# Every engine's table of turns drawn up afresh, row by row

## What was changed

All five lists of `TURNS` are written anew. There is no order that repeats from row to row any more: within a row, pieces stand a few places earlier or later than in the row before it. On PE, for instance, `qk` of the next row stands at varying places, mostly ahead of `pt3`, and `t1:0` stands behind the first 18 matmuls on zeros. In VectorE's list, pieces with two tensor operands stand at other places among those with one. On SyncE, most of the `zero` transfers (zeros into `x_slots`) stand later among the weight units. Every piece and what it computes is as before; PSUM banks, their order, and the loops of the expert part are the same. `logits` gets one more wait.

```diff
@@ -50,147 +50,148 @@
 
 TURNS = {
     "PE":
-        "t1:0 idle7:18 qk:0 idle7:8 t1:1 idle7:12 Tq:0 Tk:0 v:0 sc01:0 sc23:0 idle0:3 pt0:0 pt1:0 at0:0 pt2:0 at1:0 pt3:0 "
-        "qk:1 at2:0 at3:0 idle0:5 t2:0 t1:2 idle0:4 wo:0 idle0:8 Tq:1 t3:0 Tk:1 v:1 sc01:1 sc23:1 pt0:1 cv0:0 pt1:1 at0:1 "
-        "cv1:0 cv2:0 pt2:1 at1:1 pt3:1 qk:2 at2:1 at3:1 t2:1 cv3:0 t1:3 wo:1 t4:0 Tq:2 t3:1 Tk:2 v:2 sc01:2 sc23:2 pt0:2 "
...
-        "at3:7 ro:5 ga0:5 t2:7 cv3:6 t1:9 wo:7 dn:4 t4:6 Tq:8 t3:7 Tk:8 px:5 ga1:5 v:8 sc01:8 up0:5 sc23:8 up1:5 pt0:8 "
-        "cv0:7 Th0:5 pt1:8 at0:8 cv1:7 cv2:7 t5:6 pt2:8 Th1:5 at1:8 pt3:8 qk:9 at2:8 at3:8 ro:6 ga0:6 t2:8 cv3:7 t1:10 "
-        "wo:8 dn:5 t4:7 Tq:9 t3:8 Tk:9 px:6 ga1:6 v:9 sc01:9 up0:6 sc23:9 up1:6 pt0:9 cv0:8 Th0:6 pt1:9 at0:9 cv1:8 cv2:8 "
-        "t5:7 pt2:9 Th1:6 at1:9 pt3:9 qk:10 at2:9 at3:9 ro:7 ga0:7 t2:9 cv3:8 t1:11 wo:9 dn:6 t4:8 Tq:10 t3:9 Tk:10 px:7 "
...
+        "idle7:18 t1:0 qk:0 idle7:8 idle7:12 Tq:0 Tk:0 v:0 sc01:0 t1:1 sc23:0 idle0:3 pt0:0 pt1:0 at0:0 pt2:0 qk:1 pt3:0 "
+        "at1:0 at2:0 at3:0 idle0:5 t2:0 idle0:4 wo:0 idle0:8 Tq:1 Tk:1 t3:0 v:1 t1:2 sc01:1 sc23:1 cv0:0 pt0:1 cv1:0 "
+        "pt1:1 pt2:1 at0:1 qk:2 cv2:0 pt3:1 at1:1 at2:1 at3:1 cv3:0 t2:1 wo:1 t1:3 t4:0 Tq:2 Tk:2 t3:1 v:2 sc01:2 sc23:2 "
...
+        "t2:7 ro:5 cv3:6 wo:7 dn:4 t4:6 Tq:8 Tk:8 px:5 t3:7 t1:9 ga1:5 v:8 sc01:8 up0:5 up1:5 sc23:8 pt0:8 cv0:7 pt1:8 "
+        "at0:8 cv1:7 Th0:5 Th1:5 pt2:8 qk:9 cv2:7 pt3:8 at1:8 t5:6 at2:8 at3:8 ga0:6 t2:8 ro:6 cv3:7 wo:8 dn:5 t4:7 Tq:9 "
+        "px:6 t1:10 Tk:9 t3:8 ga1:6 v:9 sc01:9 up0:6 up1:6 sc23:9 pt0:9 cv0:8 at0:9 pt1:9 cv1:8 pt2:9 Th0:6 Th1:6 t5:7 "
+        "qk:10 pt3:9 at1:9 cv2:8 at2:9 at3:9 ro:7 ga0:7 t2:9 cv3:8 t1:11 wo:9 dn:6 Tq:10 t4:8 px:7 Tk:10 t3:9 ga1:7 v:10 "
...
     "ACT":
-        "nm1:0 hi1:0 unit:0 bias:0 unit:1 unit:2 qb:0 nm1:1 unit:3 tq:0 tk:0 cq:0 ck:0 unit:4 hi1:1 vh:0 ex0:0 ex1:0 "
...
+        "nm1:0 unit:0 bias:0 unit:1 hi1:0 qb:0 unit:2 unit:3 tq:0 tk:0 nm1:1 cq:0 ck:0 unit:4 vh:0 hi1:1 ex0:0 ex1:0 "
...
     "DVE":
-        "st1:0 ag1:0 ve1:0 nr1:0 lo1:0 unit:0 bias:0 unit:1 copies:0 st1:1 ag1:1 ve1:1 nr1:1 rc:0 rsum:0 tql:0 tkl:0 "
-        "unit:2 st1:2 unit:3 mx0:0 lo1:1 mx1:0 mx2:0 unit:4 ag1:2 mx3:0 ve1:2 unit:5 nr1:2 rcp:0 on:0 rc:1 lo2:0 rsum:1 "
...
-        "gm2:8 xl:7 sks:8 hl1:6 rcp:9 on:9 rc:10 lo2:9 gm3:8 rsum:10 r1:9 st2:9 tp:7 ag2:9 pk:7 ve2:9 tql:10 s10:7 nr2:9 "
-        "tkl:10 mr:7 mk:7 cg:7 st1:12 lm:7 fin:6 r2:8 pf:7 st3:8 pn:7 ag3:8 pa:7 ve3:8 pm:7 s11:7 mx0:10 lo1:11 mx1:10 "
-        "pp:7 s20:7 pw:7 mx2:10 ky:7 ag1:12 unit:29 nr3:8 s21:7 mx3:10 gm0:9 k8:7 pe:7 unit:30 ve1:12 gm1:9 ix:7 hl0:7 "
...
+        "st1:0 ag1:0 ve1:0 nr1:0 unit:0 bias:0 lo1:0 unit:1 st1:1 ag1:1 ve1:1 nr1:1 copies:0 rc:0 rsum:0 tql:0 tkl:0 "
+        "unit:2 unit:3 mx0:0 lo1:1 mx1:0 st1:2 mx2:0 mx3:0 ag1:2 ve1:2 skip:0 unit:4 unit:5 nr1:2 rcp:0 on:0 rc:1 lo2:0 "
...
+        "hl0:6 gm2:8 lm:6 hl1:6 rcp:9 on:9 rc:10 lo2:9 rsum:10 sks:8 gm3:8 r1:9 tql:10 tkl:10 tp:7 st2:9 pk:7 ag2:9 ve2:9 "
+        "mr:7 mk:7 s10:7 st1:12 nr2:9 fin:6 cg:7 pf:7 pn:7 r2:8 pa:7 pm:7 pp:7 pw:7 ag1:12 st3:8 ag3:8 ve3:8 s11:7 lm:7 "
+        "lo1:11 mx0:10 mx1:10 nr3:8 mx2:10 s20:7 s21:7 mx3:10 ky:7 unit:29 k8:7 gm0:9 gm1:9 pe:7 ve1:12 unit:30 hl0:7 "
...
     "POOL":
-        "rt1:0 const:0 rt1:1 rs:0 rt1:2 rs:1 rt2:0 kv0:0 skip:0 kv1:0 kl0:0 kv2:0 kl1:0 kl2:0 kv3:0 rt1:3 sk1:0 sk2:0 "
-        "kl3:0 rs:2 sko:0 rt2:1 kv0:1 kv1:1 kl0:1 rt3:0 kv2:1 kl1:1 kl2:1 kv3:1 rt1:4 sk1:1 sk2:1 kl3:1 rs:3 sko:1 rt2:2 "
...
-        "pg:4 sk2:6 kl3:6 rs:8 sko:6 sct0:4 sct1:4 rt2:7 sct2:4 sct3:4 kv0:7 kv1:7 kl0:7 rt3:6 kv2:7 kl1:7 kl2:7 kv3:7 "
...
+        "rt1:0 rt1:1 rs:0 rt1:2 rs:1 rt2:0 kv0:0 kv1:0 kl0:0 kv2:0 kl1:0 kv3:0 kl2:0 kl3:0 sk1:0 sk2:0 const:0 rt1:3 rs:2 "
+        "sko:0 rt2:1 kv0:1 kv1:1 kl0:1 sk1:1 rt3:0 kv2:1 kl1:1 kl2:1 kv3:1 sk2:1 rt1:4 kl3:1 rs:3 sko:1 rt2:2 kv0:2 kv1:2 "
...
+        "rs:8 sk2:6 sct0:4 sko:6 sct1:4 sct2:4 sct3:4 rt2:7 kv0:7 kv1:7 kl0:7 rt3:6 kv2:7 rt1:10 kl1:7 kl2:7 sk1:7 sk2:7 "
+        "kv3:7 pg:5 sko:7 sct0:5 sct1:5 kl3:7 rs:9 sct2:5 sct3:5 rt2:8 kv0:8 kv1:8 kl0:8 kv2:8 rt3:7 kl1:8 kl2:8 pg:6 "
...
     "SP":
-        "unit:3 unit:4 zero:0 unit:5 unit:6 unit:7 unit:8 zero:1 x:3 unit:9 unit:10 unit:11 unit:12 zero:2 x:4 unit:13 "
-        "unit:14 unit:15 unit:16 c:2 zero:3 x:5 unit:17 unit:18 c:3 zero:4 x:6 acc:0 unit:19 unit:20 c:4 zero:5 x:7 acc:1 "
...
+        "unit:3 unit:4 unit:5 unit:6 unit:7 unit:8 x:3 unit:9 unit:10 unit:11 unit:12 x:4 c:2 unit:13 unit:14 unit:15 "
+        "zero:0 zero:1 x:5 c:3 zero:2 zero:3 zero:4 zero:5 zero:6 unit:16 unit:17 c:4 unit:18 x:6 unit:19 unit:20 x:7 "
...
@@ -1066,6 +1067,7 @@
             def logits(row):
                 routed.wait(act, row)
                 picked_done.wait(act, row - 2)
+                ex_done.wait(act, row - 2)
                 nc.scalar.activation(lgp[row % 2][:, 0:EXPERTS], bank("ro", row)[:, 0:EXPERTS], ACT.Copy, scale=1.0 / WS)\
                     .then_inc(lg_done.sem, 1)
```

## What the kernel has to compute

```python
x = x + _L0_attn_ref(_layernorm(x), Wq, bq, Wk, bk, Wv, bv, Wo, bo)
x = x + _L0_xattn_ref(_layernorm(x), k, fside_S2_0, ctx_2048, ctx_2048, 8)
x = x + _L0_ffn_ref(_layernorm(x), gate_w, expert_gate_up, expert_down, shared_gate_up, shared_down, shared_gate_vec)

# _L0_xattn_ref
kv = vr[:, :, :, None, :] * x2r[:, :, None, :, :]
y = irfft(rfft(kv, n=2 * L) * k_f)[..., :L] + kv * skip
out = einsum('bhijl,bhil->bhjl', y, x1r)

# _L0_ffn_ref: shared part for all positions, experts by their combine weight
shared = _silu_mul(x @ shared_gate_up.T) @ shared_down.T * sigmoid(x @ shared_gate_vec.T)
acc = acc + _silu_mul(x @ w_gu.T) @ w_d.T * cw[:, None]      # for each of 16 experts
```

## Baseline

| what | value |
|---|---|
| time, median of 3 runs (lowest to highest) | 606.02 us (604.3 to 606.83) |
| time of the profiled execution | 603.87 us |
| its span in the profile | 602.1 us |
| TensorE (PE) busy | 567.4 us (94%) |
| VectorE (DVE) busy | 478.2 us (79%) |
| ScalarE (ACT) busy | 409.3 us (68%) |
| GpSimd (POOL) busy | 387.6 us (64%) |
| PE, DVE, POOL busy from 94 to 385 us | 290.51, 231.97, 237.57 us of 291 |

### Its profile

How to read it: one execution, slowest core, us unless ns; L and a number is a source line. 1 busy time by engine, 2 the same in 40 slices (tenths; PEclk the granted TensorE clock), 3 DMA queues, 4 the chain that set the end, 5 groups by cost and what they waited for, 6 DMA issues and landing times.

```text
span 602.1 us, 18455 instructions
## 1 busy us (share of the span) xinstructions
PE 567.4 (94%) x5887; PEld 464.1 (77%) x5887; DVE 478.2 (79%) x1454; ACT 409.3 (68%) x1060; POOL 387.6 (64%) x419
## 2 busy tenths in 40 slices
PE   7889899999999999999999999997899999999991
PEld 3558679888898888888888889885678878887770
DVE  4658788878878688798877686777688899999993
ACT  4877876878768778787686866843266666666660
POOL 1147768879888787878787887777300355565562
PEclk9999999999999999999999999999999999999997
DMA  7826324243242331424221120111454578888863
GB/s 221 306 81 182 108 90 124 81 133 123 84 139 85 110 116 54 151 89 133 83 96 49 51 88 20 36 45 54 136 146 142 163 226 249 247 245 233 237 187 105
DMA packets 55680, 78.97 MB, mean 131 GB/s; under 512 B 7202, under 2 KB 46370, under 8 KB 55588
## 3 DMA queue, kind: packets, MB, share of 16 engines
q1 hardware_dynamic: 37300, 48.56, 26.3%
q0 software_dynamic: 6912, 18.88, 10.7%
q10 hardware_dynamic: 11376, 10.36, 5.0%
HBM read 44.48 MB, written 33.29 MB: 129 GB/s over the span
## 4 chain that ended last, share of the span: by engine, by line
PE 77%; issue 7%; POOL 6%; DVE 4%; ACT 3%; DMA 2%; POOLq 0%; DVEq 0%; ACTq 0%
PE ps L908 11%; PE ps L787 9%; PE ps L679 7%; PE ps L714 6%; PE ps L610 6%; PE ps L809 5%; PE ps L933 4%; PE ps L734 4%; PE ps L667 4%; PE ps L718 3%; PE ps L922 3%; PE ps L898 3%; POOL kv_lo L1648 2%; PE ps L650 2%; PE ps L640 2%
## 5 line engine op out<-in xcount | busy, mean ns | idle before, releaser
L1648 POOL TENSOR_TENSOR kv_lo<-kv,kv_hi 128x512 f16<-128x512 f32 x64 | 80.9, 1265 | 29.8 <-ACT kv_hi L1050 29.1
L1713 POOL DMA_INDIRECT toeplitz_lo<-y_slots,slots x44 | 42.3, 962 | 78.4 <-DMA y_slots<-kv 59.4
L908 PE MATMUL ps<-w_gate_up_hi,toeplitz_hi 128*128 x316 | 83.7, 313 | 2.2 <-DVE toeplitz_hi L1553 2.1
L1636 POOL TENSOR_TENSOR kv<-ctx_t_sb,v_t 128x512 f32<-128x512 f32 x60 | 64.9, 1090 | 16.0 <-ACT v_t L1040 15.9
L1680 POOL DMA_INDIRECT x_slots<-x_norm,slots x60 | 65.0, 1084 | 15.1 <-issue 14.5
L1020 ACT ACTIVATE probs<-ps,row_neg_max 128x128 f32<-128x128 f32 x256 | 71.5, 391 | 0.3 <-DVE row_neg_max L1223 0.3
L679 PEld LDWEIGHTS ps<-v_ones,probs_t 128*128 128x128 f32 x512 | 62.2, 192 | 2.2
L679 PE MATMUL ps<-v_ones,probs_t 128*128 128x17 f32 x512 | 60.7, 256 | 0.0
L714 PE MATMUL ps<-kv_hi,toeplitz_hi 128*128 128x128 f16 x256 | 56.3, 220 | 1.3 <-POOL kv_lo L1648 0.8
L1608 POOL TENSOR_TENSOR ln_rstd<-ln_var,minus_half 128x1 f32<-128x1 f32 x48 | 30.3, 632 | 40.9 <-DVE ln_var L1178 40.9
L1132 ACT ACTIVATE toeplitz_hi<-ps 128x256 f16<-128x256 f32 x79 | 30.1, 383 | 38.8 <-ACT stage L1151 17.0
(11 more groups left out here) (238 smaller groups left out, 2052.3 us busy)
## 6 DMA issues: line engine op xcount, KB each, us to landing
stage<-in_w_units SPq DMA_DIRECT2D x36, 512.0 KB, 3.8
x_slots<-zeros SPq DMA_DIRECT2D x15, 512.0 KB
toeplitz_hi<-x_slots SPq DMA_DIRECT2D x40, 128.0 KB
y_slots<-stage ACTq DMA_DIRECT2D x40, 128.0 KB
y_slots<-kv ACTq DMA_DIRECT2D x39, 128.0 KB
kv_hi<-x_slots SPq DMA_DIRECT2D x20, 128.0 KB, 2.9
x_slots<-zeros SPq DMA_DIRECT2D x1, 2432.0 KB
kv_lo<-x_slots SPq DMA_DIRECT2D x19, 128.0 KB
```

Source lines behind the costliest of these rows:

```text
L908: last = nc.tensor.matmul(psum[2 + t % 2][:, 0:2 * INTER], bxT[a][t % 2][:, kc, :], egu[b][:, bass.ds(e, 1), kc, :].rearrange("p a n -> p ...
L1636: nc.gpsimd.tensor_tensor(kv[g % 2][:], cs.broadcast_to([P, SIDE, SIDE, SIDE]), vs.broadcast_to([P, SIDE, SIDE, SIDE]), ALU.mult).then_inc ...
L1648: nc.gpsimd.tensor_tensor(flat(kvh[1][g % 2]), kv[g % 2][:].rearrange("p h j i -> p (h j i)"), flat(kvh[0][g % 2]), ALU.subtract).then_inc ...
L1713: pool.indirect_dma_start(out=yg[n][j], out_offset=None, in_=ybuf[0:(last_tile(row, j) + 1) * P], in_offset=bass.IndirectOffsetOnAxis(ap=s ...
```

## Forecast, written ahead of the run

It took the steady rows as bound by PE, so the change could only win what PE loses: 606 - 4 (steady rows) - 1 (winding down) - 1 (opening) = 600, rounded up to 601 us for overlap; 592 to 610, 8 chances in 10.

## On the chip

New time over old: 1.0588, so slower.

With the new tables the kernel takes 640.73 us (639.14 to 643.5, 4 runs) against 605.23 us before (604.3 to 606.83): 1.0588 times as long, 95% interval 1.0542 to 1.0635. The forecast was 601 us and faster. The first lines are from the page of the profile after: the span, the busy times, the granted clock of TensorE in 40 slices, and the shares of the chain that ended last.

What follows compares the result with a forecast made beforehand.

Steps and rivals of the forecast that it cites:

- the steady rows: Some twelve rows, 94 to 385 us: hidden PE loss about 1 us each, a third of it won, 4 us.
- the argument that GpSimd has slack: Steady rows: two-operand DVE pieces in POOL's pauses shorten instructions such as kv_lo (1.27 us), but most doesn't reach the end.
- the opening: Start of kernel: qk:0 some 1.2 us later than 11.29, qk:1 about 2 us earlier; net 1 us won.
- The expert part: Behind the tables, after about 435 us: 150 us with PE busy for 147.56, not touched by the change.
- The winding down: From 385 to 435 us, where PE idles for 6 us: lists end in almost the same order, 1 us won.
- The way to the other side: Twelve rows: lists without slack at hand-overs make in-order PE wait 0.6 us more each, 612 us; slower overall given 0.23.

## Review

### Why the prediction was wrong

- **Main cause.** The kernel became 35.5 us slower, and about half of that, 17 us, is shown by runs to come from the orders of GpSimd and SyncE: their lists run strictly in order, and they now keep small results and weights that TensorE needs behind long work that nobody needs yet. On GpSimd, four scatters in a row (4.9 us) now stand ahead of the root of the second norm in ten of twelve turns, and ahead of skip_out, a small sum that TensorE transposes, in three. With these two put back, the new kernel took 629.1 us, some 13 us less; with both behind all four scatters in eleven turns, more often than in the new list, the old kernel took 624.8 us against 606.1. On SyncE, zero transfers stand together ahead of a weight unit, and later units behind loads and stores that wait. With the old order of transfers put back alone, the new kernel took 633.7 us, some 10 us less; with the new order of transfers alone, the old kernel took 622.3 us against 607.5. Both put back together gave 625.0 us, 17 us less. The other 18 us are left to the orders on TensorE, ScalarE and VectorE and to the rest of GpSimd's; no run takes them apart, and their cause stays open. The trace of that last kernel shows waits for kv_lo, again with scatters ahead of it, and one of 3.2 us for a half of the left operand.

- **The step that failed: the steady rows were given a gain of 4 us (a third of hidden waits put at 12 us) and no loss.** The prediction held that the change can only win what TensorE loses. In the traces the stretch from row 0 to row 13 grew by 33.1 us instead, and TensorE's idle time in the rows 1 to 13 rose from 4.9 to 17.1 us. TensorE was busy for 290.51 of 291 us in the steady rows before. That bounds what an order can win, and says nothing of what it can lose.

- **Behind it stood the argument that GpSimd has slack, so that shorter instructions there mostly don't reach the end.** For the shorter instructions that fits what was measured: skip_out fell from 1.10 to 0.63 us in the median, GpSimd's busy time from 387.6 to 372.0 us, and the time rose all the same; no run shows what these shorter instructions alone are worth. But an average slack of over 50 us in 291 was taken as slack at every hand-over. The block of scatters is 4.9 us long, and when skip_out and the root were put behind it in the old kernel, TensorE waited about 1.5 us at skip_out in each of ten rows, 15.3 us in all. The prediction didn't look at what stands ahead of skip_out and the root, although the lists show it.

- **In the opening, some 1.2 us were to be lost at the first attention product (qk:0) and 2 us won behind it, 1 us net.** qk:0 started at 12.47 us in place of 11.29, 1.2 us later, and the next one, qk:1, at 28.79 in place of 29.61, 0.8 us earlier. So far the traces bear the step out. By the down product of row 0 nothing of it can be told: with the old order of transfers that product starts at 103.7 and 106.0 us in two kernels with the old opening and at 102.8 and 105.4 us in two with the new one. With the new order of transfers it starts at 107.5, 108.3, 109.4 and 110.4 us in four kernels, whatever the other lists. The prediction left out that list altogether, though the diff gathers seven zero transfers (one of 2.4 MB, six of 0.5 MB) ahead of weight unit 16, where three stood before; the stretch lost 3.7 us where 1 us was to be won.

- **The expert part was said not to be touched, which fits**: 166.6 us before and 168.2 us after. The winding down, from the down product of row 13 to the first tile, was to win 1 us and lost 1.2 us.

- **The way to the other side was named too small and in the wrong place.** The rival forecast put 612 us, 0.6 us in each of twelve rows, on TensorE's own order against its PSUM banks. One wait of 1.5 us is of that kind (gate products waiting for the copy of qk, whose bank they take). The longer ones were at ScalarE's x_norm (up to 4.19 us), GpSimd's skip_out (2.5 us) and kv_lo (2.4 us), and VectorE's terms (2.0 us).

- **A cost that no term held: the clock.** In the kernel before, the granted clock is 1.00 up to 560 us. In the one after it falls to 1.2 GHz, the lower level, ten times ahead of 478 us, for some 3.4 us each. In windows of 2 us, the sum of 2 us times (1 - granted clock) over these stretches is 17.1 us, at most what the slower clock can have cost. It comes on top of the waits above: 4.19 us, 2.2 us and 2.3 us of idle TensorE were each followed by such a stretch. It also fits the sum of the traces: of the 39.6 us between the two profiled executions, 21.0 us are idle time of TensorE and 18.6 us are a longer busy time of the same matmuls. What it costs in the end is less certain. With five waits filled by matmuls on zeros, five stretches fewer (8.5 us of lost clock) gave 4.7 us in the trace, while the median time (639.9 us) can't be told from the unfilled one. And over the 42 executions of the kernels here, each compared with others of its own kernel, 1 us of clock lost goes with 0.6 us of time; for 17.1 us that is some 10 us, an estimate, and waits that differ between executions may be in it. So the clock's part of the 35.5 us lies anywhere from too little for the median to show up to 17 us, and no run fixes it.

The Trainium skill, page "PSUM — Partial Sum Buffer", section "Engine vs sequencer instructions", states that the queues of ScalarE, VectorE and GpSimd are strictly first in, first out. This trace agrees: logits, whose router product on TensorE ended at 105.8 us, started at 114.6 us, behind a weight unit for which ScalarE waited 6.00 us. The Trainium skill, page "Perfetto Trace Analysis", section "Tensor Engine Instruction", states that the profiler estimates the end of a matmul; in this trace three matmuls that start 0.06 us apart last 0.22 us each, so short waits of TensorE don't show as idle time.

### What to carry to other kernels

When every engine runs its own fixed list, read each list for what stands directly ahead of a piece that the bounding engine needs: the length of that block, against the time from when the piece could run to when it is needed, is the price, and the engine's share of idle time says nothing of it. Read the list of transfers with the same care as those of computing, above all where a transfer waits for another to land. A bounding engine that is busy 99% can win almost nothing from a new order and lose a lot.

### What the runs showed of the hardware

- TensorE's clock was at its lower level right behind rather short waits: after idle times of 2.2 and 4.2 us the next matmuls ran at a granted clock of 0.5. With these waits filled by matmuls on zeros it stayed at 1.00. The window from 116 to 120 us of after, behind the wait of 4.19 us:

```profile
116.00:120.00 4.00, 3.62 (x26) 3.03 (x26) 2.56 (x13) 2.65 (x4) 2.27 (x3) 0.57 0.02 4
```

Not every wait did this. In the old kernel with the block of scatters, ten waits of 1.5 to 1.7 us at skip_out, one in each row, left the clock at 1.00; in the new kernel a wait of 2.09 us (at 199 us) did too, while one stretch at the lower level, at 218 us, had no wait of 0.7 us or more right ahead of it.

- GpSimd's skip_out (128x256, both operands in SBUF) is longer where VectorE runs an instruction with two operands in SBUF beside it. In the kernel before, 14 of the 16 overlapped with qk_roped for 0.58 to 0.63 us and took 1.07 to 1.12 us; the other two took 0.63 us. Where nothing but VectorE's instructions that read an operand from PSUM ran beside it, it stayed at 0.63 to 0.64 us in the kernel after, with up to 0.53 us of overlap. In the old kernel with skip_out and the root behind the scatters, where VectorE's list is unchanged, the 12 skip_out without that neighbour took 0.63 to 0.65 us. The instruction that starts second is the one that grows: in the kernel with both put back, at 157 us, qk_roped started 0.06 us after skip_out, skip_out took 0.64 us, and qk_roped 1.13 us in place of 0.68. The usual case of before, VectorE first and GpSimd 0.06 us behind it:

```profile
199.33 0.68 DVE L1203 TENSOR_TENSOR qk_roped<-qk_biased,trig_sb 128x512 f32<-128x512 f32 x1
199.39 1.11 POOL L1666 TENSOR_TENSOR skip_out<-ctx_t_sb,skip_sum 128x256 f32<-128x256 f32 x1
```

skip_out had a median of 1.10 us before and 0.63 us after, and the 64 kv_lo (128x512) a mean of 1.27 us and 1.19 us. The first line is of before, the second of after (minimum, median and maximum in ns):

```profile
L1666 POOL TENSOR_TENSOR skip_out<-ctx_t_sb,skip_sum x16: 627/1102/1117, 55.6 to 409.7; 128x256 f32<-128x256 f32 x16
```

```profile
L1668 POOL TENSOR_TENSOR skip_out<-ctx_t_sb,skip_sum x16: 618/634/1095, 58.8 to 447.5; 128x256 f32<-128x256 f32 x16
```
